# Attention with residual and layer norm on eight cores: an eviction and a mask moved early, the last scales split over two engines, two stores issued by ScalarE

### What does this kernel compute?

```python
x, adj: (128, 128, 512) float32, (128, 128, 128) int32     # 16 heads of 32
q, k, v = heads(x @ Wq + bq), heads(x @ Wk + bk), heads(x @ Wv + bv)
scores = einsum('bhqd,bhkd->bhqk', q, k) / sqrt(32)
scores = where(adj[:, None] == 0, -inf, scores)
attn = softmax(scores, axis=-1)
y = einsum('bhqk,bhkd->bhqd', attn, v) merged over heads @ Wo + bo
z = x + y
result = (z - mean(z)) / sqrt(var(z) + 1e-5)               # over the last axis
```

### What does the change do?

VectorE adds eps to the last pair's variances and makes the shift of batch 14; GpSimd takes batches 12 and 13 one by one; ScalarE evicts the third K before unit 1's first exponentials; VectorE masks unit 1's first quarter before it transposes unit 0's first; ScalarE issues the stores of batches 12 and 14, right behind their results, and SyncE those of 13 and 15.

```diff
--- before.py
+++ after.py
@@ -142,6 +142,7 @@
         moments_ready, mean_ready = sem("moments_ready"), sem("mean_ready")
         var_ready, rstd_ready, normed = sem("var_ready"), sem("rstd_ready"), sem("normed")
         rows_hi_ready, rows_lo_ready = sem("rows_hi_ready"), sem("rows_lo_ready")
+        last_var_ready = sem("last_var_ready")
         shift_ready, final_normed = sem("shift_ready"), sem("final_normed")
 
         def w_staged(w, i):
@@ -376,7 +377,7 @@
             move_blocks(LAST, 0)
             for b in range(FINAL - GB + 1, FINAL):
                 store(b)
-            for b in (FINAL, FINAL + 1, FINAL + 3, FINAL + 2):
+            for b in range(FINAL + 1, NB, 2):
                 store(b)
             for slot in range(ROW_SLOTS):
                 sp.wait_ge(rows_stored[slot], 16 * len(range(slot, NB, ROW_SLOTS)))
@@ -445,17 +446,12 @@
                 nc.gpsimd.tensor_tensor(lo, row_cells(b), hi.bitcast(F32),
                                         ALU.subtract).then_inc(rows_lo_ready, 1)
 
-            def final_scales(b):
-
+            def last_deviations(b):
                 two = slice(b % GB, b % GB + 2)
-                pool.wait_ge(mean_ready, b + 2)
-                nc.gpsimd.tensor_tensor(var_eps[:, two], mean_var[:, two, 1], eps[:],
-                                        ALU.add).then_inc(var_ready, 2)
-                pool.wait_ge(var_ready, b + 2)
-                pool.wait_ge(*final_count(FINAL - 3 if b == FINAL else FINAL - 1))
+                pool.wait_ge(*final_count(FINAL - 1))
+                pool.wait_ge(last_var_ready, 2)
                 nc.gpsimd.tensor_tensor(rstd[:, two], var_eps[:, two], minus_half[:],
                                         ALU.pow).then_inc(rstd_ready, 2)
-                mean_shift(b)
 
             nc.gpsimd.memset(ident[:], 0.0).then_inc(cleared, 1)
             pool.wait_ge(cleared, 1)
@@ -513,8 +509,11 @@
             mean_shift(FINAL - 2)
             inverse_deviation(FINAL - 1)
             mean_shift(FINAL - 1)
-            final_scales(FINAL)
-            final_scales(FINAL + 2)
+            inverse_deviation(FINAL)
+            mean_shift(FINAL)
+            pool.wait_ge(*final_count(SHIFTED))
+            inverse_deviation(FINAL + 1)
+            last_deviations(FINAL + 2)
 
 
         @block.scalar
@@ -633,8 +632,8 @@
             w_high(Q, 3)
             evict_v(0, B)
             xT_high(1, 0)
+            k_out(2)
             exps(1, 0)
-            k_out(2)
             exps(1, 1)
             xT_high(1, 1)
             evict_v(1, A)
@@ -674,8 +673,12 @@
             probsT_out(LAST, 3)
             oT_high(LAST, 0)
             oT_high(LAST, 1)
-            for b in (FINAL - 2, FINAL - 1, FINAL, FINAL + 2):
+            final_result(FINAL - 2)
+            final_result(FINAL - 1)
+            for b in range(FINAL, NB, 2):
                 final_result(b)
+                act.wait_ge(*final_count(b))
+                nc.scalar.dma_start(out[b], row_cells(b)).then_inc(rows_stored[row_slot(b)], 16)
 
 
         @block.vector
@@ -775,6 +778,20 @@
                 if b > FINAL:
                     dve.wait_ge(shift_ready, b - FINAL)
                 nc.vector.bn_aggr(mean_var[:, b % GB, :], moments[:, b % GB, :]).then_inc(mean_ready, 1)
+
+            def last_variances(b):
+                two = slice(b % GB, b % GB + 2)
+                dve.wait_ge(mean_ready, b + 2)
+                dve.wait_ge(rstd_ready, FINAL)
+                nc.vector.tensor_scalar(var_eps[:, two], mean_var[:, two, 1], EPS, None,
+                                        ALU.add).then_inc(last_var_ready, 2)
+
+            def last_shift(b):
+                cell = slice(b % GB, b % GB + 1)
+                dve.wait_ge(shift_ready, shift_count(FINAL))
+                dve.wait_ge(rstd_ready, b + 2)
+                nc.vector.tensor_scalar(shift[:, cell], mean_var[:, b % GB, 0:1], rstd[:, cell], -1.0,
+                                        ALU.mult, ALU.mult).then_inc(shift_ready, 1)
 
             def result(b):
                 cell = b % GB
@@ -817,13 +834,13 @@
             inverse_sums(0, 0)
             inverse_sums(0, 1)
             w_low(Q, 2)
+            masked_scores(1, 0)
+            maxima(1, 0)
             turn(0, 0)
             inverse_sums(0, 2)
             w_low(K, 3)
             turn(0, 1)
             inverse_sums(0, 3)
-            masked_scores(1, 0)
-            maxima(1, 0)
             turn(0, 2)
             masked_scores(1, 1)
             maxima(1, 1)
@@ -903,7 +920,9 @@
                     residual(b)
                 moments_of(b)
                 mean_and_variance(b)
+            last_variances(FINAL + 2)
             result(FINAL + 1)
+            last_shift(FINAL + 2)
             result(FINAL + 3)
```

### What did one profiled run look like?

How to read it: one execution, slowest core, us unless ns; L and a number is a source line. 1 busy time by engine, 2 the same in 40 slices (tenths; PEclk the granted TensorE clock), 3 DMA queues, 4 the chain that set the end, 5 groups by cost and what they waited for, 6 DMA issues and landing times. The chain is left out here.

```text
span 232.2 us, 5372 instructions; the slowest of 8 cores (231.1 to 232.2 us)
## 1 busy us (share of the span) xinstructions
PE 221.8 (96%) x1826; PEld 177.0 (76%) x1826; DVE 185.0 (80%) x353; ACT 163.8 (71%) x622; POOL 129.1 (56%) x152
## 2 busy tenths in 40 slices
PE   7899989999999999999999999999999999999980
PEld 6678767787788878788787878788787878876760
DVE  0638899978797979998795949999695959988882
ACT  4659989995979785839396684829387583938732
POOL 1050454767556769776547348665437246598632
PEclk9999999999999999999999999999999999999996
DMA  4999644088847565776765534365366724435524
GB/s 100 316 303 299 202 94 95 12 208 247 251 110 197 118 172 126 197 185 166 160 146 130 130 82 100 91 151 126 88 141 120 238 55 93 90 89 141 136 90 181
DMA packets 29978, 34.69 MB, mean 149 GB/s; under 512 B 3456, under 2 KB 21888, under 8 KB 29952
## 3 DMA queue, kind: packets, MB, share of 16 engines
q1 hardware_dynamic: 29952, 34.36, 56.9%
HBM read 13.90 MB, written 4.19 MB: 78 GB/s over the span
## 5 line engine op out<-in xcount | busy, mean ns | idle before, releaser
L416 POOL TENSOR_TENSOR probs<-probs,inv_sum 128x512 f32<-128x512 f32 x62 | 65.4, 1060 | 79.7 <-DVE inv_sum L732 79.7
L575 ACT ACTIVATE probs<-probs,neg_max 128x128 f32<-128x128 f32 x256 | 99.1, 392 | 8.6 <-DVE neg_max L720 8.6
L575 ACT ACTIVATION_READ_ACCUMULATOR probs<-probs,neg_max 128x1 f32 x256 | 49.0, 192 | 0.0
L739 DVE STREAM_TRANSPOSE turned_probs<-probs 128x512 f32<-128x512 f32 x62 | 43.0, 694 | 3.6 <-POOL probs L416 3.3
L720 DVE TENSOR_REDUCE neg_max<-probs 128x4 f32<-128x512 f32 x64 | 43.9, 685 | 2.1
L712 DVE TENSOR_TENSOR probs<-scores,mask_add 128x512 f32<-128x512 f32 x64 | 42.9, 671 | 1.4 <-PE scores L998 1.4
L542 ACT ACTIVATE k_all<-kq_bank,bias_cols 128x512 f32<-128x512 f32 (+1 forms) x15 | 10.1, 672 | 31.8 <-PE kq_bank L919 30.8
L919 PE MATMUL pT_bank<-wv_hi,xT_hi 128*128 128x512 f32 x64 | 25.4, 397 | 0.0
L919 PE MATMUL pT_bank<-wv_lo,xT_hi 128*128 128x512 f32 x64 | 25.0, 391 | 0.0
L919 PE MATMUL pT_bank<-wv_hi,xT_lo 128*128 128x512 f32 x64 | 24.9, 389 | 0.0
L919 PE MATMUL kq_bank<-xT_hi,wk_hi 128*128 128x512 f32 x56 | 23.2, 415 | 0.0
(11 more groups left out here) (142 smaller groups left out, 431.6 us busy)
## 6 DMA issues: line engine op xcount, KB each, us to landing
probsT<-turned_probs SPq DMA_DIRECT2D x124, 128.0 KB, 2.7
rows<-x SPq DMA_DIRECT2D x16, 256.0 KB, 3.8
result<-rows SPq DMA_DIRECT2D x16, 256.0 KB, 2.3
x_raw<-xT SPq DMA_DIRECT2D x8, 256.0 KB, 3.7
probsT<-xT SPq DMA_DIRECT2D x4, 256.0 KB, 6.2
adj_in<-adj SPq DMA_DIRECT2D x16, 64.0 KB, 5.2
probs<-Wv SPq DMA_DIRECT2D x4, 256.0 KB, 8.4
rows<-xT SPq DMA_DIRECT2D x4, 256.0 KB, 9.4
```

The source lines that it names most:

```text
L416: nc.gpsimd.tensor_tensor(probs[two][:, heads(i), :], probs[two][:, heads(i), :], inv_sum[:, two, heads(i)].unsqueeze(2).broadcast_to([P, ...
L575: last = nc.scalar.activation(probs[two][:, h, :], probs[two][:, h, :], ACT.Exp, bias=neg_max[:, two, h:h + 1], accum_out=exp_sum[:, two, ...
L739: nc.vector.transpose(turned_probs[:, half, :, i % 2, :, :].rearrange("p b j c -> p j b c"), probs[u % 2][:, heads(i), :].rearrange("p j ( ...
```

### What were the times without the change?

| | |
|---|---|
| time, median of 3 (lowest to highest) | 234.97 us (234.35 to 235.08) |
| the profiled execution: its time / its span | 234.09 us / 232.2 us |
| spans of the 8 cores | 231.1 to 232.2 us |
| busy: TensorE, weight load, VectorE, ScalarE, GpSimd | 96%, 76%, 80%, 71%, 56% |
| all waits of TensorE's matmuls for other engines | 1.5 us on `ident` at the start, 1.1 us on `k_all` (L542), 0.7 us on `xT_hi`, 0.2 us on L712, 0.2 us on L755 |
| `result` stores: number, size, median from issue to landing | 16, 256 KB, 2.3 us |
| last TensorE matmul ends | 225.49 us |

### Did it help?

Run time stayed within half a per cent, down by 0.4%.

The changed kernel takes 234.01 us (median of 22 runs, lowest 233.43) against 234.74 us for the kernel before beside it (median of 22, lowest 234.06). The ratio is 0.996 with a 95% interval of 0.9943 to 0.9977, so about 0.9 us is gained (0.004 x 234.74), between 0.5 and 1.3 us by the interval. Five of the changed kernel's 22 executions took 20 to 31 us longer, at a granted TensorE clock of 0.82 to 0.93 on two or four cores, and all ratios and traces here leave such executions out (without them its median is 233.85 us).

A forecast was written before the change was run, and what follows sets the result against it. TensorE, busy 96% of the span, was taken to set the pace almost to the end, with saturated DMA engines for the last four stores. Gains of 1.1 early and 0.3 late sum to 1.4 us: 234.97 - 1.4 = 233.6 us, range 233.0 to 234.5.

The forecast's parts named there:

- The direction: Whole kernel: faster by over 0.3% at chance 0.82, within 0.3% at 0.15, slower at 0.03.
- early term: TensorE's wait before unit 2's Q projection: third K evicted earlier, whole 1.10 us wait goes and travels to the end.
- late term: Kernel's end: power about 0.3 us sooner, ScalarE's result 0.45, VectorE's 0.2; last two stores gain about 0.3 us.
- the mask as what keeps the exponentials on time: Unit 1's first mask and maximum move into VectorE's 0.93 us wait before the first transposition, so exponentials are not later.
- VectorE's fullness: Rival, 28 to 50 us: nearly full VectorE takes back the early gain; with later ScalarE stores, about 235.6 us; slower: 0.03.
- The jam of the stores: Last four stores saturate the DMA engines; batch 12 leaves about 1.7 us sooner, out of the jam; last two gain 0.3.
- the 0.6 us: Rival, kernel's end: ScalarE's stores begin later than SyncE's, exceeding the tail gains by some 0.6 us; slower: 0.03.

### Why was the prediction half right?

The forecast was 1.4 us gained (1.1 early, 0.3 late), to 233.6 us; measured were 234.01 us and about 0.9 us gained. The direction and the early term held; the late term was the step that failed. That the time lies in the stated range of 233.0 to 234.5 us is in part the range's width, which also holds a kernel without any gain at the end.

**Early term, right, its size in part by luck.** It said that TensorE's wait for the third K eviction, 1.1 us, goes entirely and that the gain travels to the end. The main cause of the measured outcome is just this: the stretch between the first score matmuls of units 1 and 2 fell from 13.25 us in the mean of the cores to 12.21 us, and the 186 us behind it kept their length (186.15 and 186.10 us). With the two early moves alone and the old tail, the kernel took 233.28 us beside 234.75 us for the kernel before, ratio 0.993 (0.9892 to 0.9969). The 1.1 us was read on one core. On the eight the waits were 0.3 to 1.6 us, only 0.73 us in the mean, but each was worth about 0.3 us more than its idle time, since TensorE's matmuls, which otherwise overlap, don't do so across a pause. The two errors cancel to 1.04 us, and that was luck.

**Which of the two moves, not asked.** The prediction gave the eviction the gain and saw the mask as what keeps the exponentials on time. The runs showed two roads to the same place: the eviction alone brings the stretch to 12.30 us, the mask alone to 12.32 us, each at a ratio of 0.9957. The mask alone works because the exponentials in front of the eviction start sooner: before the change, the wait on every core was the time from unit 1's first scores to VectorE's first maximum, 4.1 to 5.4 us, less 3.84 us. Only both together remove the whole wait on every core; the eviction alone left up to 0.35 us ahead of unit 2's scores, which start 0.10 us behind the end of the Q eviction.

**VectorE's fullness, rightly put aside.** The fear that VectorE, nearly full from 28 to 50 us, takes the early gain back did not come true: it was busy 21.6 of these 22 us before and 21.5 after, and the 186 us behind the stretch did not grow.

**Late term, wrong in sign.** It said that the power starts 0.3 us sooner, ScalarE's last result comes 0.45 us and VectorE's 0.2 us sooner, and the last stores gain 0.3 us. Behind the last matmul, the power starts 0.18 us sooner but lasts 0.12 us longer, so it ends only 0.06 to 0.07 us sooner. From there to ScalarE's last result the shift on VectorE saved 0.04 us (the result starts 0.42 us behind the power's end, 0.46 before), and the result comes 0.10 us sooner in all. VectorE's comes 0.14 us later. It waited for the same power before, but now the shift stands ahead of it in VectorE's list: the shift starts 0.11 us behind the power's end and the result 0.14 us behind the shift, where it had started 0.04 us behind the power. The step that failed is that a result was moved in the sum without the instruction that was put before it.

**The jam of the stores, seen but misread.** The prediction said that batch 12 leaves 1.7 us sooner and that this clears the DMA engines for the last pair. It does: batch 12's result ends 1.8 us sooner relative to the last matmul, and the engines stand idle for 0.7 us before the last pair. But two stores of 256 KB at this rate fill 1.5 us by themselves, so the end is set by when the first of the two is ready, as long as the second is ready before the first is through. That first one is VectorE's, and it became later. Nor had the jam held the last pair back. With only the stores of batches 12 and 14 given to ScalarE, and GpSimd adding eps and making the shift as before, the queue was empty for 0.2 us ahead of the last pair, and yet the stores ended within the same 0.1 us behind the last matmul as in the kernel before.

The span of the changed kernel ended 6.80 us behind the last matmul instead of 6.69. With VectorE's eps and shift and all stores issued by SyncE it ended at 6.82 us; with GpSimd's and ScalarE's stores, at 6.71 us. So ScalarE's stores are neither the gain nor the loss, and the 0.6 us that the prediction held possible for them as a loss did not come. The 0.1 us is near the scatter of the tail (6.80 us also in the kernel with the two early moves alone), so what is shown is that nothing was gained there and that the last pair's transfer follows VectorE's result; an exact size of the loss is not. The added eps and the shift were only run together, so which of them costs how much rests on the timeline, and a kernel with VectorE's result ahead of its shift was not run.

In the Trainium skill, "DMA: Bandwidth & Descriptors", under "Issuing engines are not separate DMA queues", it is said that transfers of all issuing engines run on the same 16 DMA engines, and that issuing from several saves only the time of the issue. The traces here agree: 1.5 us for the last pair, whether SyncE issued both or ScalarE one of them.

**Sum as measured:** 1.04 - 0.1 = 0.9 us, and 0.004 x 234.74 = 0.9 us. They agree, but loosely: the 1.04 is a mean of eight cores in one pair of executions, while the metric takes the slowest core and its interval is 0.5 to 1.3 us.

### What carries over to other kernels?

Read a wait on all cores before it goes into a sum: one core's 1.1 us stood for 0.3 to 1.6 us. Compare the stretch that holds the wait too, for it shrank here by 0.3 us more than the wait. Where two engines' orders feed one wait, moving either work forward may be enough, and the two gains don't add. At the end of a kernel, when the last stores fill the DMA engines, count from the first of them that becomes ready; a small operation handed to the engine that makes it can cost more than it saves elsewhere, as the 0.21 us shift did here.

### What did the runs show of the hardware?

A pause of TensorE in a row of 128x512 matmuls cost about 0.3 us beyond its idle time: 0.57 to 1.87 us of stretch for waits of 0.26 to 1.57 us on the eight cores. The last two 256 KB stores took 1.5 us together, about 350 GB/s. The same 128x2 power on GpSimd took 0.71 us behind GpSimd's own addition and 0.83 us behind VectorE's, on every core; why is open. A single-column multiplication took 0.21 us on VectorE and 0.27 us on GpSimd, but as a link in VectorE's list it moved the next result's start from 2.57 to 2.71 us behind the last matmul.
